# Cross-attention and gated multi-head attention in fp32: identity products in TensorE's early gaps, key weights first, gate parts kept in SBUF

**Trace summary.** The page is one execution under the profiler, slowest core; times in us unless marked ns, Lnnn a source line. Parts: engine busy times, 40 slices in busy tenths (PEclk is TensorE's granted clock), DMA queues, the critical chain, the costliest instruction groups (busy, mean ns, idle before and its releaser), DMA issues.

```text
span 499.5 us, 6424 instructions
## 1 busy us (share of the span) xinstructions
PE 469.1 (94%) x2309; PEld 286.2 (57%) x2309; DVE 346.6 (69%) x616; ACT 225.3 (45%) x323; POOL 292.2 (58%) x165
## 2 busy tenths in 40 slices
PE   2996999689999999999999999999999999999997
PEld 2895666455455555555555555455555554554596
DVE  3647779347678787787787786868787877875632
ACT  1136865414354545353545454453545453537300
POOL 4402615636496767767775859595858667674000
PEclk9999999979999999999999999999999999999999
DMA  8500242811411111211111111102111111440332
GB/s 287 189 2 0 71 120 55 205 41 23 191 43 34 43 34 32 53 25 43 23 53 22 44 43 35 44 23 53 42 24 43 32 34 45 93 121 1 107 106 86
DMA packets 24512, 32.04 MB, mean 64 GB/s; under 512 B 10337, under 2 KB 17154, under 8 KB 24066
## 3 DMA queue, kind: packets, MB, share of 16 engines
q1 hardware_dynamic: 21824, 26.59, 19.2%
q0 software_dynamic: 1152, 4.19, 2.9%
q10 hardware_dynamic: 1506, 0.86, 0.6%
HBM read 18.59 MB, written 8.65 MB: 55 GB/s over the span
## 4 chain that ended last, share of the span: by engine, by line
PE 66%; DVE 22%; ACT 5%; issue 3%; DMA 1%; POOL 1%; ACTq 0%; DVEq 0%
PE psO L1311 19%; PE psM L1163 12%; PE psS L1281 9%; PE psS L1293 9%; DVE row_max L874 6%; DVE k L815 4%; DVE qq L810 4%; DVE kk L814 4%; ACT prob L697 3%; PE psM L1084 3%; PE psS L1189 2%; PE psS L1338 2%; PE psM L1145 2%; PE psO L1327 2%; PE psM L1338 2%
## 5 line engine op out<-in xcount | busy, mean ns | idle before, releaser
L469 POOL TENSOR_TENSOR acc<-acc,prob 128x1024 f32<-128x1024 f32 x90 | 214.1, 2378 | 56.0 <-ACT prob L697 49.3
L874 DVE TENSOR_REDUCE row_max<-psM 128x1 f32<-128x512 f32 x256 | 169.6, 689 | 73.3 <-PE psM L1163 69.5
L697 ACT ACTIVATE prob<-psS 128x1024 f32<-128x1024 f32 x128 | 130.7, 1023 | 152.1 <-PE psS L1293 152.1
L1311 PE MATMUL psO<-prob,v_raw 128*64 128x512 f32 x512 | 124.9, 609 | 0.0
L1163 PE MATMUL psM<-kk,qq 128*128 128x512 f32 x256 | 101.3, 428 | 3.6 <-DVE row_max L874 0.6
L1281 PE MATMUL psS<-qq,kk 128*128 128x512 f32 x256 | 82.5, 403 | 0.0
L1293 PE MATMUL psS<-qm,k 66*128 66x512 f32 x256 | 80.9, 397 | 0.0
L1163 PEld LDWEIGHTS psM<-kk,qq 128*128 128x128 f32 x256 | 44.8, 189 | 54.9 <-issue 37.2
L1311 PEld LDWEIGHTS psO<-prob,v_raw 128*64 128x64 f32 x512 | 31.4, 137 | 57.2 <-issue 50.1
L469 POOL TENSOR_TENSOR acc<-prob 128x1024 f32<-128x1024 f32 x15 | 35.4, 2361 | 46.0 <-ACT prob L697 46.0
L1281 PEld LDWEIGHTS psS<-qq,kk 128*128 128x128 f32 x256 | 47.0, 189 | 23.2 <-issue 11.8
(11 more groups left out here) (179 smaller groups left out, 501.8 us busy)
## 6 DMA issues: line engine op xcount, KB each, us to landing
qm<-qq SPq DMA_DIRECT2D x16, 256.0 KB, 3.0
v_d<-xnT POOLq DMA_DIRECT2D x8, 512.0 KB, 4.8
v_raw<-v_d SPq DMA_DIRECT2D x16, 256.0 KB, 2.8
wide<-weight_d SPq DMA_DIRECT2D x32, 128.0 KB, 2.8
x_sb<-in_x_dram SPq DMA_DIRECT2D x4, 512.0 KB, 8.3
xnT<-in_x_t_dram SPq DMA_DIRECT2D x2, 1024.0 KB, 11.2
base_d<-x_sb SPq DMA_DIRECT2D x1, 2048.0 KB, 8.5
wo_raw<-in_L_ffn_Wo_dram SPq DMA_DIRECT2D x2, 512.0 KB, 6.4
```

The costliest lines, as they stand in the source:

```text
L469: nc.gpsimd.tensor_tensor(acc[:, u % 2, :], *ins, ALU.add).then_inc(sum_done, 1)
L697: act.activation(prob[:, s % NPB, :], psS[:, s % 2, :], ACT.Exp, scale=SCALE).then_inc(exp_done, 1)
L874: dve.reduce_max(row_max[:, m // NH, m % NH:m % NH + 1], unit_half(psM, m % NH), AX.X).then_inc(max_found, 1)
L1311: mm = pe.matmul(unit_half(psO, u % 2)[half * DH:(half + 1) * DH, :], v_raw[u % NS][:, t, :], unit_half(prob[:, (NT * u + t) % NPB, :], ha ...
```

**Timings so far.**

| | before |
|---|---|
| median of 3 runs | 500.32 us |
| the three runs | 500.32, 496.8, 500.98 us |
| profiled execution, its time | 501.07 us |
| its span | 499.5 us |
| TensorE matmul busy | 469.1 us (94%) |
| VectorE busy | 346.6 us (69%) |
| GpSimd busy | 292.2 us (58%) |
| ScalarE busy | 225.3 us (45%) |
| mean granted clock of TensorE | 0.993 |

**Task.**

```python
def _L0_xattn_ref(x1, x2, x3, Wq, bq, Wk, bk, Wv, bv):
    q = jnp.einsum('bsc,dc->bsd', x1, Wq) + bq
    k = jnp.einsum('bsc,dc->bsd', x2, Wk) + bk
    v = jnp.einsum('bsc,dc->bsd', x3, Wv) + bv
    attn = jax.nn.softmax(jnp.einsum('bqd,bkd->bqk', q, k), axis=-1)
    return jnp.einsum('bqk,bkd->bqd', attn, v)

def _L0_ffn_ref(x, Wq, Wkv, Ws, Wo, bo):          # H = 8 heads, DH = 64, TOPK = 3
    s = jax.nn.sigmoid(x @ Ws)
    vals, idx = jax.lax.top_k(s, TOPK)
    scores = jnp.zeros_like(s).at[bi, ti, idx].set(vals)
    # q, k, v of every head; scale = DH ** -0.5
    attn = jax.nn.softmax(jnp.einsum('bhid,bhjd->bhij', q * scale, k), axis=-1)
    out = jnp.einsum('bhij,bhjd->bhid', attn, v)
    proj = jnp.einsum('bhtd,hde->bhte', out, Wo) + bo[None, :, None, :]
    return jnp.einsum('bhte,bth->bte', proj, scores)

x = x + _L0_xattn_ref(_layernorm(x), ctx_1024, ctx_1024, ...)
x = x + _L0_ffn_ref(_layernorm(x), ...)
```

**Modification.** It has four parts.

- TensorE gets products of the identity with itself, whose results nobody reads: 28 before the key products, 5 after them, 5 after the fold, 12 ahead of the turning of xn.
- The loads of the first weights change queues: `wkT` is the first of SyncE's queue, `wq_sb` the second of ScalarE's. `bk`, `wq` and `bq` get semaphores of their own, and VectorE centres wq before it waits for bq.
- The gates' high and low parts are laid out side by side, for four row tiles at a time, turned in one go for each four, and kept in SBUF as `gate_st`; `bo_st` holds, for each of the four, `bo` in that tile's rows and zeros in the others. Before, the turned parts went to DRAM and came back in four transfers. The bias pairs start one score tile earlier and all eight end within unit 0. `bo_raw` is loaded by 16 transfers instead of 4, and GpSimd splits it before its adds to x.
- The second pair of logit chunks is computed one value tile earlier, the turning of the logits too, and the turning of the gates one value tile later.

```diff
+            def keep_busy(count, dst):
+                for _ in range(count):
+                    pe.transpose(dst, ident[:, :], ident[:, :])
+            pe.wait_ge(consts_done, 4)
+            keep_busy(28, bank(3)[:, 0:P])
-            pe.wait_ge(keys_landed, 16 * 3)
+            pe.wait_ge(keys_landed, 16 * 2)
...
             mm.then_inc(kT_done, 1)
+            keep_busy(5, bank(3)[:, 0:P])
...
             mm.then_inc(fold_done, 1)
+            keep_busy(5, bank(3)[:, 0:P])
...
             out1(1)
+            pe.wait_ge(sub1_done, 1)
+            keep_busy(12, psM[:, 0:P])
             for k in range(4):
                 turn_xn(k)
...
-            sp.dma_start(wq_sb[:, :, :], wq1...).then_inc(fold_landed, 16)
+            sp.dma_start(wkT[:, :, :], wk1_t...).then_inc(keys_landed, 16)
...
-            act.dma_start(wkT[:, :, :], wk1_rows).then_inc(keys_landed, 16)
-            act.dma_start(bk_col[:, :], bk1).then_inc(keys_landed, 16)
-            act.dma_start(bq_col[:, :], bq1).then_inc(fold_landed, 16)
+            act.dma_start(wq_sb[:, :, :], wq1...).then_inc(wq_landed, 16)
+            act.dma_start(bk_col[:, :], bk1).then_inc(bk_landed, 16)
+            act.dma_start(bq_col[:, :], bq1).then_inc(bq_landed, 16)
...
-            dve.wait_ge(fold_landed, 32)
+            dve.wait_ge(wq_landed, 16)
             dve.reduce_sum(row_mean[:, :], wq_sb[:, :, :], AX.X).then_inc(mean_done, 1)
-            dve.tensor_copy(bq_wide...).then_inc(wq_centred, 1)
...
+            dve.wait_ge(bq_landed, 16)
+            dve.tensor_copy(bq_wide...).then_inc(wq_centred, 1)
...
-            for row in (0, 32, 64, 96):
-                sp.dma_start(bo_raw[row:row + H, :], bo2).then_inc(small_landed, 16)
+            for half in range(2):
+                for j in range(QUAD):
+                    for part in range(2):
+                        row = half * DH + (2 * j + part) * H
+                        sp.dma_start(bo_raw[row:row + H, j, :], bo2).then_inc(bo_landed, 16)
...
-            sp.wait_ge(gate_stored, 16)
-            sp.wait_ge(bo_split, 3)
-            for row in (0, 32, 64, 96):
-                sp.dma_start(gate_st[row:row + H, :].bitcast(F32),
-                             gate_d[1 + row // 32 % 2].rearrange("(h g) i -> h (g i)", h=H)).then_inc(gates_back, 16)
...
+            pool.wait_ge(bo_landed, 16 * 16)
+            nc.gpsimd.tensor_copy(bo_st[:, :, :], bo_raw[:, :, :]).then_inc(bo_split, 1)
+            pool.wait_ge(bo_split, 1)
+            nc.gpsimd.tensor_tensor(bo_st[DH:P, :, :], bo_raw[DH:P, :, :], bo_st[DH:P, :, :], ALU.subtract).then_inc(bo_split, 1)
...
             keep_v(6)
-            keep_v(7)
             keep_logits(2)
             keep_logits(3)
-            keep_v(8)
+            keep_v(7)
             act.wait_ge(logits_summed, 1)
             act.activation(g_exp[:, :, :], g_rank[:, :, :], ACT.Exp, scale=-1.0).then_inc(gate_exp, 1)
+            keep_v(8)
...
+            keep_v(14)
             act.wait_ge(gate_turned, 1)
-            act.copy(g_unitT[:, :, :], psO[:, HALF:HALF + 3 * P]).then_inc(gate_row, 1)
+            act.copy(gate_st[:, :, :].rearrange("p q n -> p (q n)"), unit_half(psO, 1)).then_inc(gate_kept, 1)
+            act.copy(g_unitT[:, :], psO[:, 0:P]).then_inc(gate_row, 1)
...
-            first_maxima(6)
+            first_maxima(4)
             dve.wait_ge(logits_turned, 1)
...
-            dve.tensor_copy(g_hi[:, :], g_unit[:, :]).then_inc(gate_step, 1)
-            dve.wait_ge(gate_step, 6)
-            dve.tensor_tensor(g_lo[:, :], g_unit[:, :], g_hi[:, :], ALU.subtract).then_inc(gate_step, 1)
+            for twice in range(2):
+                dve.tensor_copy(g_parts[:, :, twice, :, 0, :], gates4).then_inc(gate_step, 1)
+            dve.wait_ge(gate_step, 7)
+            for twice in range(2):
+                dve.tensor_tensor(g_parts[:, :, twice, :, 1, :], gates4, g_parts[:, :, twice, :, 0, :], ALU.subtract).then_inc(gate_step, 1)
...
-            BIAS_AT = (6, 8, 11, 13)
+            BIAS_AT = (2, 5, 7, 10, 12)
             for u in range(U - 1):
-                if u == 1:
-                    add_bias(7)
...
-                    add_bias(4)
                     add_bias(5)
+                    add_bias(6)
...
-                    add_bias(6)
+                    add_bias(7)
...
             value_tile(6)
             first_maxima()
-            value_tile(7)
             for c in range(2, 4):
                 pe.wait_ge(xT_lo_kept, c + 5)
                 logit_chunk(c)
-            first_maxima()
-            value_tile(8)
+            value_tile(7)
             first_maxima()
             pe.wait_ge(logits_kept, 4)
...
             mm.then_inc(logits_turned, 1)
+            value_tile(8)
+            first_maxima()
...
             value_tile(13)
-            pe.wait_ge(gate_step, 7)
+            value_tile(14)
+            pe.wait_ge(gate_step, 9)
...
-            for part, src in enumerate((g_unit[:, :], g_hi[:, :].bitcast(F32), g_lo[:, :].bitcast(F32))):
-                mm = pe.transpose(psO[:, HALF + part * P:HALF + (part + 1) * P], src, ident[:, :])
-            mm.then_inc(gate_turned, 1)
-            value_tile(14)
+            for q in range(G // QUAD):
+                pe.transpose(psO[:, HALF + q * P:HALF + (q + 1) * P],
+                             g_parts[:, q, :, :, :, :].rearrange("p a j b h -> p (a j b h)").bitcast(F32), ident[:, :])
+            pe.transpose(psO[:, 0:P], g_unit[:, :], ident[:, :]).then_inc(gate_turned, 1)
             value_tile(15)
...
                 if r == 0:
-                    pe.wait_ge(gate_row, 1)
-                    pe.wait_ge(gates_back, 64)
-                    pe.wait_ge(bo_split, 3)
+                    pe.wait_ge(gate_kept, 1)
+                    pe.wait_ge(bo_split, 2)
...
-                    mm = pe.matmul(unit_half(psO, 1)[:, g % 2 * C:(g % 2 + 1) * C], gate_st[:, g * P:(g + 1) * P], bo_st[:, :],
+                    mm = pe.matmul(unit_half(psO, 1)[:, g % 2 * C:(g % 2 + 1) * C], gate_st[:, g // QUAD, :], bo_st[:, g % QUAD, :],
                                    start=True, stop=True)
...
-                    if u == 0 and t > 1:
-                        gate_bias(t - 2)
-                    if u == 1 and t == 0:
-                        gate_bias(7)
+                    if u == 0 and t:
+                        gate_bias(t - 1)
...
                     if t == 7 and u == 0:
-                        gate_bias(6)
+                        gate_bias(7)
```

More of the change, by code:

```diff
@@ L41, in build @@
     ND = 4
+    QUAD = 4
     DW = P // ND
@@ L48, in build @@
     v_d = nc.dram_tensor("v_d", (B, H, P, NT * DH), F32, kind="Internal").ap()
-    gate_d = nc.dram_tensor("gate_d", (3, P, P), F32, kind="Internal").ap()
+    gate_d = nc.dram_tensor("gate_d", (P, P), F32, kind="Internal").ap()
     weight_d = nc.dram_tensor("weight_d", (B, T), F32, kind="Internal").ap()
@@ L73, in build @@
         ones = sb("ones", [P, DW])
-        bo_st = sb("bo_st", [P, C], F32R)
-        gate_st = sb("gate_st", [P, B * T], F32R)
+        bo_st = sb("bo_st", [P, QUAD, C], F32R)
+        gate_st = sb("gate_st", [P, G // QUAD, P], F32R)
         row_max = sb("row_max", [P, NT, NH])
@@ L121, in build @@
          bk_col, bq_col, bq_wide, bv_sb, bo_raw, shift,
-         stats, mean_var, rstd, mx1, sum1, rsum1, g_exp, g_sig, g_rank, g_unit, g_hi, g_lo, g_unitT, before, spare), \
+         stats, mean_var, rstd, mx1, sum1, rsum1, g_exp, g_sig, g_rank, g_unit, g_parts, g_unitT, before, spare), \
             (prob, acc, den_sb, wide) = overlay(
@@ L127, in build @@
              ("prob1", [P, B, NT * KEYS], F32), ("probT", [P, B, NT * KEYS], F32), ("bk_col", [P, CC], F32),
-             ("bq_col", [P, CC], F32), ("bq_wide", [P, CC, P], F32), ("bv_sb", [1, C], F32), ("bo_raw", [P, C], F32),
+             ("bq_col", [P, CC], F32), ("bq_wide", [P, CC, P], F32), ("bv_sb", [1, C], F32), ("bo_raw", [P, QUAD, C], F32),
              ("shift", [P, G], F32),
@@ L132, in build @@
              ("g_exp", [P, G, H], F32), ("g_sig", [P, G, H], F32), ("g_rank", [P, G, H], F32),
-             ("g_unit", [P, P], F32), ("g_hi", [P, P], F32R), ("g_lo", [P, P], F32R),
-             ("g_unitT", [P, 3, P], F32), ("before", [P, H, H], F32), ("spare", [P, 8], F32)],
+             ("g_unit", [P, P], F32), ("g_parts", [P, G // QUAD, 2, QUAD, 2, H], F32R),
+             ("g_unitT", [P, P], F32), ("before", [P, H, H], F32), ("spare", [P, 8], F32)],
             [("prob", [P, NPB, T], F32), ("acc", [P, 2, T], F32), ("den_sb", [P, T // ND], F32),
@@ L175, in build @@
         keys_landed = sem("keys_landed")
-        fold_landed = sem("fold_landed")
+        bk_landed = sem("bk_landed")
+        wq_landed = sem("wq_landed")
+        bq_landed = sem("bq_landed")
         v1_landed = sem("v1_landed")
@@ L224, in build @@
         bo_cleared = sem("bo_cleared")
+        bo_landed = sem("bo_landed")
+        gate_kept = sem("gate_kept")
         v1_cleared = sem("v1_cleared")
```

(55 more changed lines are left out.)

**Forecast.** TensorE was taken to bound the kernel nearly everywhere; 4.55 + 3.4 + 1.2 + 0.7 + 1.0 - 0.8 - 1.0 = 9.05 us, so 500.3 becomes 491.3 us, 8 in 10 between 488.0 and 495.5.

**Effect.** New time over old: 0.9725, so faster.

| | before | after |
|---|---|---|
| median | 500.65 us (4 runs) | 485.28 us (4 runs) |
| lowest to highest | 496.8 to 501.01 us | 484.33 to 489.26 us |
| profiled execution, its time | 501.07 us | 485.43 us |
| its span | 499.5 us | 483.6 us |
| TensorE matmul busy | 469.1 us (94%) | 463.4 us (96%) |

The ratio is 0.9725, 95% interval 0.9653 to 0.9797: faster by 15.4 us in the medians, where 9 us were forecast.

The account below looks back on a forecast made before the run.

Parts of the forecast that it names:

- the start: First stage: centring wq no longer waits for bq, so TensorE follows without a long pause; about 1.0 us gained.
- The gap at the first bias pair: Unit 0: the wait for gates sent through DRAM goes, 4.55 us, and full clock returns behind it, 3.4 us.
- the low clock behind it: 100 to 110 us: granted clock averages 0.66; full clock expected without the gap, 3.4 us gained.
- 1.0 us back for VectorE: Unit 0: with the gap gone, sixteen maxima and the bias adds bring VectorE close to TensorE; 1.0 us taken off.
- The last bias pair: It no longer follows the splits of unit 2, which held TensorE; 1.21 us gained.
- The gates turned one tile later: Turning the gates one value tile later covers a TensorE wait of 0.73 us.
- The twelve identity products ahead of the turning of the normalised rows: Before xn is turned: they last 1.7 us but fill a gap of only 0.50 us; about 0.8 us lost.
- The sixteen small loads: Loads of bo, issued while GpSimd is busy, should land before bo is needed at 38 us.
- The strongest way to the other side: Late bo loads, delayed turnings and a new wait in unit 0 end slower, about 503 us; slower given 0.03.

**Why the prediction was wrong: direction right, start mis-sized.**

**Main cause of the outcome.** The change made the kernel 15.4 us faster (500.65 to 485.28 us) by two about equal parts: the first stage became 7.0 us shorter, and the first unit of attention (unit 0) with the wait behind it 8.5 us, because its bias products no longer wait 4.55 us for gates that come through DRAM and run at full clock behind that place. The first part comes mostly from TensorE's clock. Before, TensorE ran at 1.2 GHz until about 36 us: 32 score products took 7.06 us, after the change 3.76 us. Without the products of the identity (whose results nobody reads), all else as changed, the kernel took 491.56 us, 6.3 us more, with 7.06 us for the same products. With them as the only change to the kernel before, the score products took 3.76 us; the time was then 495.7 us beside 499.55 us, a gain that its scatter does not quite set apart from none. The clock can also rise early by itself: in the changed kernel with neither these products nor the new loads, one execution of 486.69 us had its score products at 3.76 us, while its others took up to 495.18 us. So the identity products seem to make regular what else comes by chance.

**The step that failed: the start.** The forecast gave it 1.0 us for earlier weights less 0.8 us for the cost of twelve identity products, 0.2 us together. The 38 others it called free while keys are awaited, and it put their gain at nothing without a reason. Measured: 7.02 us to the first value tile, of which 1.5 us are there without the identity products and 5.5 us come with them. What it had wrong was TensorE's pace at the start. It does not say what clock it took; the granted clock stands at 1.00 from 15 to 22 us before the change, and read as 2.4 GHz that leaves nothing to gain. The durations of the same trace contradict it. Products of 128x256 from the values' weights took 2.02 us for four at 22 us; eight in the same shape took 1.95 us at 36 us, twice the pace. The range of 488.0 to 495.5 us missed by this one term: 9.05 - 0.2 + 7.0 = 15.9 us, and the spans differ by 15.9 us. That this comes out so closely is in part luck, since smaller misses in the other terms cancel.

**The gap at the first bias pair: right as a whole, its parts less so.** The forecast took the 4.55 us wait for the gates' way through DRAM, 3.4 us for the low clock behind it, and gave 1.0 us back for VectorE, 6.95 us. From the first scores of unit 0 to those of unit 1 it took 31.74 us before and 24.45 us after, 7.29 us less; with the gates in SBUF it is 24.44 to 24.46 us in all five traces, with identity products or without, so this gain does not hang on the other parts of the change. The wait is gone. For the low clock, filling the gap with identity products in the kernel before kept the granted clock at 1.00, and from the first bias pair on the same products took 4.63 us instead of 7.07: 2.4 us where 3.4 were forecast. Beside the gap, TensorE's idle time in unit 0 grew from 0.86 to 1.38 us, 0.5 us where 1.0 was taken off. These parts give 4.55 + 2.4 - 0.5 = 6.5 us; the remaining 0.8 us is not accounted for. The waits for VectorE in unit 0 after the change are 0.43 and 0.69 us, below, and 0.25 us at the last bias pair but one; before they were 0.21, 0.22 and 0.25 us.

```profile
87.99 0.50 PE L1179 MATMUL psM<-kk,qq 128*128 128x512 f32 x1 [0.43 <-DVE row_max L881]
89.19 0.50 PE L1179 MATMUL psM<-kk,qq 128*128 128x512 f32 x1 [0.69 <-DVE row_max L881]
```

**The last bias pair: right.** Forecast 1.21 us, measured 1.26 us in unit 1.

**The gates turned one tile later: mostly given back.** Forecast 0.73 us, measured 0.25 us from the first value tile to unit 0. The wait for the gates' low part is gone, but a wait for VectorE's maxima grew:

```profile
70.81 1.09 PE L1179 MATMUL psM<-kk,qq 128*128 128x512 f32 x2 [1.73 <-DVE row_max L881]
```

The wait at that place was 0.35 us before. In both kernels these products start 6.34 us after the turning (transposing) of the logits, at 74.18 and 80.52 us before and at 64.47 and 70.81 us after, since VectorE computes the ranks in between. With the logits turned earlier, TensorE has one group of projection products, 1.4 us, less to do in that time.

**The twelve identity products ahead of the turning of the normalised rows: not settled.** Forecast 0.8 us of cost. In two traces with the old order of loads, with and without identity products, both with the third group of cross-attention products starting at 31.4 us, the turning began at 37.82 us with the twelve and at 36.39 us without, 1.4 us earlier; but without them the twelve products of the first projection ran at 1.2 GHz for the most part, and the first value tile started at 45.17 and 45.29 us, the same. The projection can slow down with the twelve too: in the changed kernel its first products took 1.19 and 1.06 us a pair, where a pair takes 0.63 us at full clock. Leaving only the twelve out of the changed kernel gave 488.84 us against 485.28, and its profiled execution was slowed already before their place.

**The sixteen small loads: right.** They kept SyncE issuing for 7.51 us and GpSimd was done with the split at 28.5 us, ahead of its first add to x at 29.51 us. The forecast set the bound at 38 us; since all moved up, the margin shrank to 1 us.

**The strongest way to the other side** was that late loads of bo hold GpSimd past 38 us, the identity products delay both turnings, and a new wait in unit 0 keeps the gap and the low clock. None of it occurred: GpSimd was done with bo at 28.5 us, the first turning began at 35.85 us instead of 44.16, and the first bias pair waits for nothing, with a granted clock of 1.00.

**What to carry to other kernels.**

Check the clock at the start of a kernel by the duration of one shape of product early and late, not by the granted clock alone; where the first stage runs at half speed, products whose results nobody reads, placed in its idle time, can lift it. An idle gap of TensorE costs more than its length: here 4.55 us of waiting cost another 2.4 us behind it, in products at 1.2 GHz, and in another execution a gap of 4.42 us cost 1.1 us. Small operands that one engine makes and another wants a few microseconds later are laid out in SBUF rather than sent through DRAM.

**What the runs showed of the hardware.**

- The granted clock showed 1.00 over stretches at the start in which products ran at half speed: 32 products in 7.06 us where the same 32 took 3.76 us after the change. TensorE was busy for all of the 10 us from 20 to 30 us before the change and still ran at half speed at 29 us, with 16 score products in 3.51 us, where 16 took 2.00 us after it. Later falls are recorded: 0.50 with half speed from 102 to 107 us before.
- When the clock first rises varies. In the kernel with only the gates' part changed it was up at 14.5 us in the profiled execution; with the new loads as well it rose only at about 35 us. That executions of one kernel differ so is read from their times: of 32 runs of the kernel before, eight were at 493.1 to 494.8 us, two at 496.7 and 497.4 us and the rest at 498.9 to 503.2. Why it rises early in some was not found.
- Transposes of the identity raised the clock and kept it up: after 28 of them eight key products took 1.06 us instead of 2.08, and 34 in the gap held the granted clock at 1.00. The Trainium skill, "TensorE: Matmul & The Clock Gate" (Part 4, "PE-mode transpose"), says that full speed does not engage for transpose mode, as it does not count as busy in the same way. These products were written as `pe.transpose` and are named MATMUL in the trace, which does not show the mode; as far as they ran in it, the runs differ, and the measurement decides.
- The clock can fall after short waits too: after a wait of 1.92 us for x in one execution the granted clock was 0.50 over the 10 us from 20 to 30 us, and after the change it still averages 0.83 over 20 to 30 us and 0.84 over 40 to 50 us.
